# Local attention with exponentials in place in PSUM, PSUM operands for two VectorE products, and a new order on four engines

**Trace summary.** The page is one execution under the profiler, slowest core; times in us unless marked ns, Lnnn a source line. Parts: engine busy times, 40 slices in busy tenths (PEclk is TensorE's granted clock), DMA queues, the critical chain, the costliest instruction groups (busy, mean ns, idle before and its releaser), DMA issues. The chain is left out here.

```text
span 1634.4 us, 26635 instructions
## 1 busy us (share of the span) xinstructions
PE 1314.9 (80%) x9094; PEld 619.7 (38%) x9156; DVE 1267.1 (78%) x1905; ACT 989.5 (61%) x2252; POOL 871.0 (53%) x989
## 2 busy tenths in 40 slices
PE   3488998989989875776788888868778888888596
PEld 1122222222222213453455555543335555555343
DVE  5778888878888634336999999959569999999593
ACT  4246666666666662225788887743257777777522
POOL 4566767676766001114777777730067777777100
PEclk8579999999999997787999999998979999999898
DMA  3433333333333101001111111101011111111001
GB/s 102 93 59 65 66 65 66 65 65 62 69 59 70 23 1 51 1 2 33 24 24 24 24 24 24 24 7 40 12 24 24 24 24 24 24 24 24 1 0 54
DMA packets 161402, 60.92 MB, mean 37 GB/s; under 512 B 139722, under 2 KB 153076, under 8 KB 161268
## 3 DMA queue, kind: packets, MB, share of 16 engines
q1 hardware_dynamic: 161268, 59.22, 17.1%
HBM read 8.73 MB, written 2.10 MB: 7 GB/s over the span
## 5 line engine op out<-in xcount | busy, mean ns | idle before, releaser
L639 DVE TENSOR_REDUCE row_max<-max_ps 128x2 f32<-128x1024 f32 x256 | 313.0, 1223 | 70.3 <-PE max_ps L451 68.9
L691 ACT ACTIVATE prob<-scores_ps 128x1024 f32<-128x1024 f32 x256 | 262.2, 1024 | 147.5 <-PE scores_ps L431 144.0
L1313 PE MATMUL la_ring<-lw_wqkv,la_hT 128*128 128x512 f32 x384 | 230.4, 687 | 26.5 <-ACT la_hT L1539 13.6
L1544 ACT ACTIVATE la_prob<-la_s,la_bias,la_inv 128x128 f32<-128x128 f32 x512 | 229.1, 474 | 32.0 <-DVE la_bias L1467 31.7
L1657 POOL TENSOR_TENSOR la_turned<-la_raw,lw_rot 128x1024 f32<-128x1024 f32 x64 | 168.5, 2632 | 128.9 <-ACT la_raw L1556 127.9
L431 PE MATMUL scores_ps<-stack 128*128 128x512 f16 x512 | 155.5, 386 | 41.9 <-ACT prob L691 41.1
L1663 POOL TENSOR_TENSOR la_turned<-la_turned,la_swapped 128x1024 f32<-128x1024 f32 x64 | 151.0, 2359 | 60.5 <-DVE la_swapped L1442 60.4
L1442 DVE TENSOR_TENSOR la_swapped<-la_raw,lw_rot 128x512 f32<-128x512 f32 x128 | 164.1, 1321 | 14.5 <-ACT la_raw L1556 14.5
L465 PE MATMUL heads_ps<-prob,v_pad 128*32 128x512 f32 x1024 | 137.3, 608 | 1.1 <-ACT prob L691 1.1
L1369 PE MATMUL la_o<-la_probT,la_v_back 128*64 128x64 f32 x1024 | 72.3, 239 | 69.6 <-DVE la_probT L1495 69.4
L451 PE MATMUL max_ps<-stack 24*128 24x512 f16 x512 | 102.5, 397 | 31.3 <-DVE row_max L639 18.9
(11 more groups left out here) (164 smaller groups left out, 2894.9 us busy)
## 6 DMA issues: line engine op xcount, KB each, us to landing
la_v_back<-la_v_own SPq DMA_DIRECT2D x112, 128.0 KB, 2.3
X<-in_x SPq DMA_DIRECT2D x8, 256.0 KB, 5.3
stack<-stack_tok SPq DMA_TRANSPOSE x128, 3.2
out<-X SPq DMA_DIRECT2D x8, 256.0 KB, 2.4
lw_wqkv<-in_wqkv SPq DMA_DIRECT2D x2, 768.0 KB, 4.7
stack<-shift_row SPq DMA_DIRECT2D x64, 2.0 KB
lw_rot<-in_rot SPq DMA_DIRECT2D x2, 512.0 KB, 6.3
lw_w<-in_fw SPq DMA_DIRECT2D x2, 341.0 KB
```

The source lines that it names most:

```text
L639: nc.vector.tensor_reduce(row_max[:, grp % 2, w // 2, :, w % 2], max_ps[:], AX.X, ALU.max).then_inc(max_made, 1)
L691: nc.scalar.activation(prob[:, c % 4, 2 * pr:2 * pr + 2, :], scores_ps[:], ACT.Exp, scale=1.0 / LOGIT_SCALE).then_inc(exp_made, 1)
L1313: mm = nc.tensor.matmul(ring_ps[:, r % 2, :], hT[:, b % 2, t * P:(t + 1) * P], wqkv[:, at:at + INNER], start=True, stop=True)
L1544: ins = nc.scalar.activation(prob[:, T % 2, h, :], s_ps[:, place(h), :], ACT.Exp, bias=bias[:, T % 2, h:h + 1], scale=inv[:, T % 4, h:h + ...
```

**Timings so far.**

| | before |
|---|---|
| time, median of 3 | 1635.84 us |
| profiled execution: time; span in the trace | 1636.19 us; 1634.4 us |
| busy share of the span: TensorE, VectorE, ScalarE, GpSimd | 80%, 78%, 61%, 53% |
| rotation's swapped product, VectorE, 128 instructions | 164.1 us, 1321 ns each |
| rotation's plain product, GpSimd, 64 instructions | 168.5 us, 2632 ns each |
| exponentials, ScalarE, 512 instructions | 229.1 us, 474 ns each |
| division, VectorE, 128 instructions | 89.2 us, 697 ns each |
| maxima, VectorE, 64 instructions | 78.3 us, 1223 ns each |

**Computes.**

```python
def _layer(x, wqkv, qs, ksc, wo, ...):            # x: (8, 512, 128), run twice
    q, k, v = jnp.split(shift_token(x) @ wqkv, 3, axis=-1)   # 8 heads of 64 each
    q, k = l2norm(q) * qs, l2norm(k) * ksc
    q, k = rotary_xpos(q, k)       # q * cos * scale + rotate_half(q) * sin * scale; k with 1 / scale
    x = x + local_attention(q, k, v) @ wo
    h = shift_token(x); mu = h.mean(-1); var = h.var(-1)
    ...                                            # normalise, gated MLP, add
def local_attention(q, k, v):      # windows of 64 queries, keys of own and previous window
    sim = jnp.einsum('bhwid,bhwjd->bhwij', bq * 8.0, bk)
    mask = (i < j) | (i > j + WINDOW) | (j == -1)
    attn = jax.nn.softmax(jnp.where(mask, -jnp.finfo(sim.dtype).max, sim), axis=-1)
    return jnp.einsum('bhwij,bhwjd->bhwid', attn, bv)
```

**Patch.** The exponentials are written back into `s_ps`, and the division reads them there and writes `prob` in SBUF; the next scores now wait for both divisions. The swapped product reads Q and K from the ring's PSUM bank instead of the SBUF copy, in four instructions of 256 elements instead of two of 512, and the bank is free only after it. Half of the probT copy moves from VectorE to ScalarE, the copy of the output from ScalarE to VectorE (one slot later), and the token shift of the batch end from GpSimd to ScalarE. The order of the work in a slot is new on TensorE, VectorE and ScalarE. The orders are summed up in comments here.

```diff
-        PROJ_Q, TURN_Q, PROJ_K, TURN_K, PROJ_V = range(5)
+        PROJ_Q, PROJ_K, TURN_Q, PROJ_V, TURN_K = range(5)
...
             def ring_free(r):
                 if use in (PROJ_Q, PROJ_K):
-                    pe.wait_ge(raw_made, 2 * T + SIDE[use] + 1)
+                    pe.wait_ge(swap_made, 2 * T + SIDE[use] + 1)
...
             def scores(T):
                 if T > 0:
-                    pe.wait_ge(exp_made, T)
+                    pe.wait_ge(shared, 2 * T)
...
+            def prob_turn(T, half):
+                pe.wait_ge(shared, 2 * T + half + 1)
+                if T > 0:
+                    pe.wait_ge((pT_low, pT_high)[half], T)
...
             # TensorE, one slot (T = n, R = n - 2, U = n - 3, O = n - 4):
-            # scores(U), Q(T), turn Q(R), prob_turn(O), K(T), square mean, turn K(R), wo, mean, weigh(O), V(T)
+            # Q(T), K(T), prob_turn(O, 0), scores(U), turn Q(R), prob_turn(O, 1), V(T), turn K(R),
+            # square mean, mean, wo, weigh(O)
...
-            def rotate(T):
-                dve.wait_ge(raw_made, 2 * T + 2)
-                src = raw[:, T % 2].rearrange("p s (h w f) -> p s h w f", w=2, f=LD // 2)
+            def rotate(T, side):
+                dve.wait_ge(raw_made, 2 * T + side + 1)
+                src = ring_ps[:, r % 2, :].rearrange("p (h w f) -> p h w f", w=2, f=LD // 2)
                 for w in range(2):
-                    sines = rot[:, t, :, 1, w * 32:(w + 1) * 32].unsqueeze(2).to_broadcast([P, 2, LH, 32])
-                    ins = nc.vector.tensor_tensor(dst[:, :, :, w, :], src[:, :, :, 1 - w, :], sines, ALU.mult)
+                    sines = rot[:, t, side, 1, w * 32:(w + 1) * 32].unsqueeze(1).to_broadcast([P, LH, 32])
+                    ins = nc.vector.tensor_tensor(dst[:, :, w, :], src[:, :, 1 - w, :], sines, ALU.mult)
...
             def share(T, half):
+                if T - 1 > 0:
+                    dve.wait_ge(pT_filled, 2 * (T - 2) + half + 1)
-                nc.vector.tensor_tensor(prob[:, par, heads], prob[:, par, heads],
+                nc.vector.tensor_tensor(prob[:, T % 2, heads], s_ps[:, heads],
                                         inv_sum[:, heads].unsqueeze(2).to_broadcast([P, 4, KEYS]),
                                         ALU.mult).then_inc(shared, 1)
...
             # VectorE, one slot (N = n - 1, out = n - 5):
-            # share(O), maxima(U), rotate(N), take_probT(O, 0 and 1), norms(N), take_kT(R), x += , C =
+            # share(O), take_out(out), rotate(T, 0), rotate(T, 1), maxima(U), take_high(O), take_kT(R),
+            # norms(N), C = , x +=
...
-            def exps(T, heads):
-                for h in heads:
-                    ins = nc.scalar.activation(prob[:, T % 2, h, :], s_ps[:, place(h), :], ACT.Exp,
+            def exps(T, e):
+                for h in range(e, LH, 2):
+                    ins = nc.scalar.activation(s_ps[:, place(h), :], s_ps[:, place(h), :], ACT.Exp,
                                                bias=bias[:, T % 2, h:h + 1], scale=inv[:, T % 4, h:h + 1],
-                                               accum_out=sums[:, T % 2, h:h + 1])
+                                               accum_out=sums[:, T % 2, place(h):place(h) + 1])
...
+            def take_low(T):
+                nc.scalar.activation(probT[:, 0:4], pT_ps[:, 0:4], ACT.Copy).then_inc(pT_low, 1)
...
             # ScalarE, one slot:
-            # squares(N), raw Q(T), qT(R), exps 0-3 (U), raw K(T), exps 4-7 (U), VAR, inverse_norms(N), csq,
-            # take_out(O), values(T)
+            # raw Q(T), raw K(T), squares(N), take_low(O), qT(R), values(T), exps even heads (U),
+            # exps odd heads (U), csq, inverse_norms(N), shift, VAR
...
             # GpSimd, one slot: polish(N), scale_keys(N), [shift, before only], spin(T)
```

More of the change, by code:

```diff
@@ L1212, in local_attention @@
         pT_filled = sem("pT_filled")
-        pT_made = sem("pT_made")
+        pT_low, pT_high = sem("pT_low"), sem("pT_high")
         o_filled = sem("o_filled")
@@ L1230, in run @@
             over(slot, T_LAST)
-        PROJ_Q, TURN_Q, PROJ_K, TURN_K, PROJ_V = range(5)
+        PROJ_Q, PROJ_K, TURN_Q, PROJ_V, TURN_K = range(5)
         SIDE = {PROJ_Q: 0, PROJ_K: 1, PROJ_V: 2, TURN_Q: 0, TURN_K: 1}
         def ring_index(T, use):
-            return 5 * (T + 2 * (use % 2)) + use
+            return 5 * (T + 2 * (use in (TURN_Q, TURN_K))) + use
         def ring_tile(r):
-            return r // 5 - 2 * (r % 5 % 2)
+            return r // 5 - 2 * (r % 5 in (TURN_Q, TURN_K))
         def ring_used(r):
@@ L1347, in scores @@
                 mm.then_inc(s_filled, 1)
[L1349 to L1356, removed]
+            def prob_turn(T, half):
+                pe.wait_ge(shared, 2 * T + half + 1)
+                if T > 0:
+                    pe.wait_ge((pT_low, pT_high)[half], T)
+                for j in range(4 * half, 4 * half + 4):
+                    mm = nc.tensor.transpose(pT_ps[:, j, :], prob[:, T % 2, j, :], ident[:])
+                mm.then_inc(pT_filled, 1)
             def weigh(T, half):
@@ L1363, in weigh @@
                         pe.wait_ge(oT_made, T)
-                pe.wait_ge(pT_made, 2 * T + half + 1)
+                if half == 0:
+                    pe.wait_ge(pT_low, T + 1)
+                    pe.wait_ge(pT_high, T + 1)
                 for pair in (2 * half, 2 * half + 1):
@@ L1370, in weigh @@
                                                   (v_back, v_own)[w][:, at, h, :],
-                                                  probT[:, h, 64 * w:64 * w + 64], start=True, stop=True)
+                                                  probT[:, place(h), 64 * w:64 * w + 64], start=True, stop=True)
                 mm.then_inc(o_filled, 1)
@@ L1375, in slot @@
                 T, R, U, O = (tile_or_none(n - x) for x in (0, 2, 3, 4))
+                if T is not None:
+                    project(T, PROJ_Q)
+                    project(T, PROJ_K)
+                if O is not None:
+                    prob_turn(O, 0)
                 if U is not None:
                     scores(U)
-                if T is not None:
-                    project(T, PROJ_Q)
                 if R is not None:
@@ L1382, in slot @@
                 if O is not None:
-                    prob_turn(O)
+                    prob_turn(O, 1)
                 if T is not None:
-                    project(T, PROJ_K)
+                    project(T, PROJ_V)
+                if R is not None:
+                    transpose(R, TURN_K)
                 b = ended(n - 7)
@@ L1390, in slot @@
                                      ).then_inc(m_filled, 1)
-                if R is not None:
-                    transpose(R, TURN_K)
+                b = ended(n - 6)
+                if b is not None:
+                    pe.wait_ge(sh_made, 2 * (b + 1))
+                    nc.tensor.matmul(m_ps[:], mean_of[:], shifted[:], start=True, stop=True
+                                     ).then_inc(m_filled, 1)
                 b = ended(n - 5)
@@ L1401, in slot @@
                     mm.then_inc(m_filled, 1)
[L1402 to L1406, removed]
                 if O is not None:
@@ L1409, in slot @@
                     weigh(O, 1)
-                if T is not None:
-                    project(T, PROJ_V)
             run(pe, slot)
@@ L1431, in _ @@
             dve.wait_ge(ready, 1)
-            def rotate(T):
-                t = T % TPB
-                dve.wait_ge(raw_made, 2 * T + 2)
+            def rotate(T, side):
+                t, use = T % TPB, (PROJ_Q, PROJ_K)[side]
+                r = ring_index(T, use)
+                dve.wait_ge(raw_made, 2 * T + side + 1)
                 if T > 0:
                     dve.wait_ge(added_rot, T)
-                src = raw[:, T % 2].rearrange("p s (h w f) -> p s h w f", w=2, f=LD // 2)
-                dst = swapped[:].rearrange("p s (h w f) -> p s h w f", w=2, f=LD // 2)
+                src = ring_ps[:, r % 2, :].rearrange("p (h w f) -> p h w f", w=2, f=LD // 2)
+                dst = swapped[:, side].rearrange("p (h w f) -> p h w f", w=2, f=LD // 2)
                 for w in range(2):
-                    sines = rot[:, t, :, 1, w * 32:(w + 1) * 32].unsqueeze(2).to_broadcast([P, 2, LH, 32])
-                    ins = nc.vector.tensor_tensor(dst[:, :, :, w, :], src[:, :, :, 1 - w, :], sines, ALU.mult)
+                    sines = rot[:, t, side, 1, w * 32:(w + 1) * 32].unsqueeze(1).to_broadcast([P, LH, 32])
+                    ins = nc.vector.tensor_tensor(dst[:, :, w, :], src[:, :, 1 - w, :], sines, ALU.mult)
                 ins.then_inc(swap_made, 1)
@@ L1472, in share, with take_high, take_out @@
             def share(T, half):
-                par, heads = T % 2, slice(4 * half, 4 * half + 4)
+                heads = slice(4 * half, 4 * half + 4)
                 dve.wait_ge((exp_half, exp_made)[half], T + 1)
```

(75 more changed lines are left out.)

**Outcome.** Faster: a run takes 2.2% less time than it did.

The changed kernel takes 1598.86 us (median of 4 runs, 1597.27 to 1601.15) against 1636.55 us of the kernel before in the same comparison: ratio 0.9775, 95% interval 0.976 to 0.9789, 37.7 us less.

The account below looks back on a forecast made before the run. VectorE bounds an attention tile at about 10.0 us; after the change the held scores tile's loop does, at 9.4 us mean. 64 tiles x 0.6 = 38 us off 1635.8 gives 1598 us, range 1555 to 1636.

Parts of the forecast that it names:

- VectorE was the bound, and its waiting for GpSimd the cost: Attention layers: VectorE, 94.55 us busy in 100, bounds a tile; about 1.9 us of its time a tile is waiting for GpSimd.
- The step: Rotation's swapped product: one PSUM operand ends the 1.9 us wait; four halves take 1.4 to 1.6 us, division stays 0.7.
- the loop through the held scores tile: Attention slot: scores, maximum, bias, exponentials, second division, next scores; about 8.8 us plain, 11 in one of four, mean 9.4.
- The long slot as TensorE's output projection: One attention slot in four: TensorE adds the output projection (4 us), so the scores' loop takes 11 us.
- The sum: Both attention layers: 0.6 us of a possible 1.5 kept a tile, 64 tiles, 38 us off 1635.8, giving 1598.
- The rival that would have made it slower: Scores' loop: bias product waits up to 1.9 us for GpSimd, delaying exponentials; 10.4 us a tile, 1661 us; slower: chance 0.16.

**Why the prediction was right on the time and wrong on one of its reasons.**

The forecast was 1598 us; the measurement is 1598.86 us. The main cause of the gain is that VectorE's swapped product and division no longer have two operands in SBUF and so no longer wait for GpSimd: the same new order took 1703.78 us with neither operand in PSUM and 1598.86 us with both. In that order the gain hangs above all on the division, whose time the forecast had taken as given.

- **VectorE was the bound, and its waiting for GpSimd the cost: right.** In the kernel before, a pair of swapped products took 3.44 us beside GpSimd's plain product. With only that source moved to PSUM in the old order, the pair took 1.29 us and the kernel 1581.51 us against 1636.62 (ratio 0.9671). That run read another PSUM tile than Q and K, so it leaves the right rotation out and holds no PSUM bank for longer; it prices the wait, not a finished kernel. In the changed kernel VectorE's work fell to 8.3 us a tile (88.72% of 9.38 us), where the forecast had some 8. The Trainium skill, on the page "SBUF — State Buffer", section "SBUF: two separate sides", says that a VectorE instruction with two SBUF inputs and a GpSimd instruction that reads SBUF exclude each other for a whole instruction. The traces agree with it, down to a division that took 2.81 us when it started 0.07 us behind a GpSimd sum of 2.34.
- **Which operand carries the gain: wrong.** The step said that the swapped product's operand saves 1.9 us a tile and that "the division stays at 0.7 us". Both durations came out (1.42 us for the four products, 691 ns a division), but the swapped product's operand was not what made the time. The new order had already moved the swapped products away from GpSimd's plain product: with Q and K read from SBUF again they took 2.33 us and the kernel 1602.87 us, 4 us more than the change and within the spread of the two kernels' runs. The order moved the divisions under GpSimd's sum instead. With the exponentials written to SBUF again, so that the division reads two SBUF tensors, a division took 1450 ns in the mean instead of 691 and the kernel 1654.21 us, 55 us more than the change. The new order with neither operand in PSUM took 1703.78 us, 67 us more than the kernel before; from there the swapped product's operand alone gains 50 us and the division's alone 101, so what one of them is worth depends on the other.
- **The limit that takes over, the loop through the held scores tile: right in its size, not in all its links.** It was priced at 8.8 us in a plain slot, 11 us in one of four and 9.4 us in the mean. The trace has 8.74, 10.65 and, in the mean, 9.38 (37.52 / 4); but a second slot of the four is long too, 9.41 us, which makes up for the 0.35 that the longest lacks. What makes it long was not tested. The forecast itemised 5.8 us of the plain loop and put the other 3.0 down to waits of the copies. About half of these are the scores' own matmuls, 1.41 us; the bias is then ready 0.92 us before the first exponential. The last link before the exponentials is not the bias but ScalarE's copy of the values behind the V projection: with half of that projection left out, ScalarE's wait fell from 0.70 to 0.27 us, the plain slot to 8.31 us and the kernel to 1576.56 us.
- **The long slot as TensorE's output projection: about half.** The projection sums four terms on TensorE; with only one of them left, that slot was 1.08 us shorter, not the 1.91 us that it lies above a plain one. VectorE adds the projection to its input ahead of the divisions and waited 0.94 us for it, and this part went. The rest, 0.7 to 0.8 us between the second division and the next maximum, stayed; the trace then shows the swapped product waiting 0.63 us for ScalarE's copy behind the token shift that the change gave to ScalarE. That the shift is the cause was not tested.
- **The sum: two terms mis-sized that cancel.** A tile took 10.16 us before (40.64 / 4), not 10.0, so the loops gave 49.6 us rather than 38. Against that stand 16.0 us of slower fill and drain of the two pipelines, which the sum had left out; they come with the new order, as the kernels in the old one do not have them. The rest of the program was 1.4 us shorter, so 14.6 us are lost: 49.6 - 14.6 = 35.0 us, the difference of the two profiled spans (1634.4 and 1599.4). That the total came within 1 us of the forecast is luck: the two errors are over 10 us each.
- **The rival that would have made it slower: it did not happen, but the danger was real.** It said that the bias product, still with two SBUF operands, would wait for GpSimd inside the loop. In the changed kernel it takes 167 ns; in the new order without the PSUM operands it took 1502 ns in the mean, and ScalarE stood idle for it for 24.7 us in 200.

**What to carry to other kernels.**

Where VectorE and GpSimd work at the same time, look in the order of time at every VectorE instruction with two SBUF inputs, its duration beside its best one; one operand in PSUM removed the wait here for the swapped product in the old order and for the division in the new one. A new order can move the overlap to another instruction, so price each one at its new neighbour: here the same reordering was worth +67 us without the PSUM operands and -38 us with them. The single operand in the old order, without a reordering, reached 1581.51 us against 1598.86, though with wrong data and no bank held, so that is the variant to build and measure first. A reordered pipeline is also to be priced at its ends: fill and drain took back 16.0 us of a steady gain of 49.6.

**What the runs showed of the hardware that was not expected.**

- The wait hits small instructions too. A bias product of 128x8 elements took 0.17 us in some slots and 2.21 in another of the new order without PSUM operands, and the small product behind the norms took 645 ns in the changed kernel against 178 before (both between 830 and 1030 us), and it now ends at 926.56 us, together with GpSimd's plain product (926.53).
- The overlap costs GpSimd too: its plain product took 2632 ns in the mean before and 2354 after.
- Exponentials that write to PSUM show 437 to 442 ns in the mean, those that write to SBUF 465 to 482. The Trainium skill, on the page "ScalarE: Activation LUTs", section "Step-by-step: what each stage is for", calls PSUM the lower-latency destination; the trace agrees on the single instruction. But the distance from one exponential to the next stayed the same (902.55 to 902.99 before, 924.13 to 924.57 after, 0.44 us both), so exponentials in a row got no faster by it.
